# First layer's attention: two heads side by side in the rows of TensorE's array, maxima of two banks in one VectorE operation

**Profiler page.** One profiled execution on the slowest core, in us unless ns is written; L12 is line 12 of the kernel. 1 busy time (PEld: TensorE's weight loads), 2 busy tenths in 40 slices (PEclk: granted clock), 3 DMA queues, 4 the chain that ended last, 5 costly groups with the idle time before them and its releaser, 6 DMA issues. The chain is left out here.

```text
span 3093.6 us, 62146 instructions
## 1 busy us (share of the span) xinstructions
PE 2736.0 (88%) x16018; PEld 1859.1 (60%) x16018; DVE 1977.2 (64%) x4811; ACT 1375.3 (44%) x2157; POOL 1083.4 (35%) x1590
## 2 busy tenths in 40 slices
PE   3649999999999869999574999999999997999984
PEld 2425554555455469999562555555555555999974
DVE  2678888888888513222376777787878773333327
ACT  0316666666666512222360455554555554444431
POOL 1031111111111235540012566666666663555100
PEclk9969999999999979999756999999999998999986
DMA  6844444444444376762592666566666664877439
GB/s 221 261 91 71 71 72 67 74 71 73 71 67 73 58 262 210 213 206 68 144 309 54 146 142 148 133 154 138 145 144 140 148 142 124 233 230 225 123 101 271
DMA packets 501692, 440.40 MB, mean 142 GB/s; under 512 B 115344, under 2 KB 373232, under 8 KB 499312
## 3 DMA queue, kind: packets, MB, share of 16 engines
q1 hardware_dynamic: 455760, 371.24, 51.9%
q0 software_dynamic: 20000, 55.68, 5.1%
q10 hardware_dynamic: 25856, 12.59, 1.4%
HBM read 221.14 MB, written 115.41 MB: 109 GB/s over the span
## 5 line engine op out<-in xcount | busy, mean ns | idle before, releaser
L1524 DVE TENSOR_REDUCE d_maxima<-d_ps_m 128x1 f32<-128x512 f32 x1024 | 676.4, 688 | 106.2 <-PE d_ps_m L1597 96.1
L1489 ACT ACTIVATE d_probs<-d_ps_s 128x1024 f32<-128x1024 f32 x512 | 503.7, 1022 | 369.3 <-PE d_ps_s L1578 369.3
L2126 ACT ACTIVATE d_probs<-d_ps_s 128x512 f32<-128x512 f32 (+1 forms) x704 | 371.6, 559 | 425.0 <-PE d_ps_s L2306 423.6
L1597 PE MATMUL d_ps_m<-d_k,d_q 96*128 96x512 f32 x1024 | 397.8, 433 | 19.6 <-DVE d_ps_o L1505 19.1
L1003 PEld LDWEIGHTS c_ps_y<-c_down,c_hT 128*128 128x128 f32 x3328 | 405.2, 192 | 10.9
L1003 PE MATMUL c_ps_y<-c_down,c_hT 128*128 128x128 f32 x3328 | 405.9, 275 | 0.0
L992 PE MATMUL c_ps_h<-c_xT,c_up 128*128 128x256 f32 x1664 | 401.2, 385 | 0.0
L1027 POOL DMA_INDIRECT routed<-c_y,c_tags x288 | 278.1, 966 | 287.1 <-DVE c_y L1102 212.4
L1457 POOL DMA_INDIRECT slots_in<-d_rows,d_index x128 | 124.5, 972 | 691.0 <-DMA d_rows<-xn 632.0
L1597 PEld LDWEIGHTS d_ps_m<-d_k,d_q 96*128 96x128 f32 x1024 | 196.0, 192 | 275.8 <-DVE d_maxima L1524 220.9
L2306 PE MATMUL d_ps_s<-d_qk 98*128 98x512 f32 (+3 forms) x1024 | 350.2, 394 | 6.1 <-DMA d_qk<-d_mT 6.0
(11 more groups left out here) (285 smaller groups left out, 3536.2 us busy)
## 6 DMA issues: line engine op xcount, KB each, us to landing
d_qk<-d_parts SPq DMA_DIRECT2D x768, 128.0 KB
c_down<-in_down SPq DMA_DIRECT2D x152, 256.0 KB
c_up<-in_up SPq DMA_DIRECT2D x76, 258.0 KB
c_up<-in_up SPq DMA_DIRECT2D x76, 256.0 KB
c_rows<-slots_in SPq DMA_DIRECT2D x144, 132.0 KB, 2.6
d_q<-q SPq DMA_DIRECT2D x128, 128.0 KB
d_rows<-xn SPq DMA_DIRECT2D x256, 64.0 KB
slots_in<-w_pads POOLq DMA_DIRECT2D x9, 1056.0 KB, 6.3
```

Of the source, the lines that this page charges most:

```text
L1489: act.activation(probs[:, offset % PROBS, 2 * pair:2 * pair + 2, 0:wide], pair_scores(kb, pair), ACT.Exp, scale=L.scale).then_inc(exps, 1)
L1524: dve.tensor_reduce(maxima[:, h, qb:qb + 1], ps_m[r][:, :], AX.X, ALU.max).then_inc(drained, 1)
L1597: mm = pe.matmul(bank[:, 0:wide], q[g][0:M_ROW, h, qb * P:(qb + 1) * P], k[g][0:M_ROW, h, 0:wide], start=True, stop=True)
L2126: act.activation(probs[kb][:, i * heads:(i + 1) * heads, :], ps_s[r][:, 0:heads * wide].rearrange("p (h n) -> p h n", h=heads), ACT.Exp, s ...
```

**Timings so far.**

| what | value |
|---|---|
| time, median of 3 runs | 3095.23 us (3093.0 to 3099.82) |
| the profiled execution's own time | 3095.6 us |
| its span in the profile | 3093.6 us |
| busy, TensorE matmul / weight load | 2736.0 / 1859.1 us |
| busy, VectorE / ScalarE / GpSimd | 1977.2 / 1375.3 / 1083.4 us |
| maxima of the first layer, VectorE (L1524) | 676.4 us in 1024 operations |
| exponentials of the first layer, ScalarE (L1489) | 503.7 us in 512 operations |

**Computes.**

```python
xn = _layernorm(x, axis=-1)
q = (xn @ Wq + bq).reshape(16, 512, 16, 8)      # k and v likewise
q = jnp.einsum('bnhe,ei->bnhi', q, Wp)          # k likewise
scores = jnp.einsum('bnhi,bmhi->bnhm', q, k) / math.sqrt(8)
attn = jax.nn.softmax(scores, axis=-1)
s = jnp.einsum('bnhm,bmhe->bnhe', attn, v).reshape(16, 512, 128)
```

**Modification.**

- The four heads of a group become two pairs. The 32 or 34 rows of the first head of a pair lie from partition 0, those of the second from partition 64, and each head's matmul is issued with that place in the array. The zero rows and their clearing are gone.
- The maxima matmuls of a pair fill two neighbouring banks; one VectorE operation reduces both. There are two such buffers (four banks) where there were three banks, and the two kinds of transpose use these buffers in turn as well.
- Scores use three single banks in turn, and ScalarE takes the exponential of one head at a time.
- The two operations that split the maxima move from VectorE to GpSimd.
- Loads of q and k, and the writing of the maxima, are one DMA for each side: eleven loads a unit where there were six, two writings where there was one.
- The multiplication with v stands between the second pair's scores and its maxima.

```diff
     USED = len(L.products) * ROW
-    causal = l == 1
-    LEAD = 2 * TPB if causal else 2 * TPB - 1
-    BANKS = 3
-    TURN = GH
-    TURN_AT, LOAD_AT = (0, 0) if causal else (1, 2)
-    LAG = 2 if causal else 1
+    SIDES, PAIRS, APART = 2, 2, P // 2
+    LEAD = 2 * TPB - 1
+    BANKS, S_BANKS = 2, 3
+    S_BATCH = PER_BATCH * GH
+    TURN = PAIRS
+    TURN_AT, LOAD_AT, LAG = 1, 2, 1
     PROBS = 4
     with ExitStack() as ctx:
         sb, psum, sem = alloc(nc, ctx)
         S = lambda name: L.semaphore(f"d_{name}")
-        q = [sb(f"d{l}_q{g}", [P, GH, SEQ], F32R) for g in range(GROUPS)]
-        k = [sb(f"d{l}_k{g}", [P, GH, SEQ], F32R) for g in range(GROUPS)]
-        v = sb(f"d{l}_v", [P, GROUPS, TPB, GH, VC])
-        probs = sb(f"d{l}_probs", [P, PROBS, GH, SEQ])
-        masked_scores = sb(f"d{l}_masked", [P, BANKS, SEQ])
-        maxima = sb(f"d{l}_maxima", [P, GH, TPB])
-        m_parts = sb(f"d{l}_m_parts", [P, 2, GH, TPB])
-        mT = sb(f"d{l}_mT", [2 * GH * TPB, 2, P])
-        o = sb(f"d{l}_o", [P, SEQ])
-        inv = sb(f"d{l}_inv", [P, 2, TPB, GH])
-        out = sb(f"d{l}_out", [P, TPB, P])
-        ps_s = psum(f"d{l}_ps_s", 4)
-        ps_m = [psum(f"d{l}_ps_m{i}") for i in range(BANKS)]
-        ps_o = psum(f"d{l}_ps_o")
+        q = [sb(f"d0_q{g}", [P, PAIRS, SEQ], F32R) for g in range(GROUPS)]
+        k = [sb(f"d0_k{g}", [P, PAIRS, SEQ], F32R) for g in range(GROUPS)]
+        v = sb("d0_v", [P, GROUPS, TPB, GH, VC])
+        probs = sb("d0_probs", [P, PROBS, GH, SEQ])
+        maxima = sb("d0_maxima", [P, GH, TPB])
+        m_parts = sb("d0_m_parts", [P, SIDES, 2, PAIRS, TPB])
+        mT = sb("d0_mT", [2 * GH * TPB, 2, P])
+        o = sb("d0_o", [P, SEQ])
+        inv = sb("d0_inv", [P, 2, TPB, GH])
+        out = sb("d0_out", [P, TPB, P])
+        ps_s = [psum(f"d0_ps_s{i}") for i in range(S_BANKS)]
+        ps_m = [psum(f"d0_ps_m{i}", PAIRS) for i in range(BANKS)]
+        ps_o = psum("d0_ps_o")
...
-        dispatch_pool, dispatch_act, dispatch_pe, dispatch_dve = dispatch(L, w, sb, ps_m[0], ps_m[1], dispatched)
-        LOADS = len(RUNS[0]) + len(RUNS[1]) + 1
+        dispatch_pool, dispatch_act, dispatch_pe, dispatch_dve = dispatch(
+            L, w, sb, ps_m[0][:, 0:SEQ], ps_m[1][:, 0:SEQ], dispatched)
+        LOADS = SIDES * (len(RUNS[0]) + len(RUNS[1])) + 1
...
+        def s_item(b, offset, h):
+            nb, g, kb, _, _ = at(b, offset)
+            place = GH * (TPB * g + kb) + h
+            if place >= S_BANKS:
+                free = S_BATCH * nb + place - S_BANKS + 1
+            else:
+                free = S_BATCH * (nb - 1) + max(p for p in range(S_BATCH) if p % S_BANKS == place) + 1
+            return S_BATCH * nb + place, place % S_BANKS, free
+        def rows_of(side, first, last):
+            return slice(APART * side + first, APART * side + last)
 
...
                     for dst, src, runs in ((q, L.q, RUNS[0]), (k, L.k, RUNS[1])):
-                        for at, part, count in runs:
-                            rows = src[g * GH:(g + 1) * GH, part:part + count, :, tokens]
-                            sp.dma_start(dst[g][at * ROW:(at + count) * ROW, :, :].bitcast(F32),
-                                         rows.rearrange("h i r t -> (i r) h t")).then_inc(qk_in[g], 16)
+                        for side in range(SIDES):
+                            for at, part, count in runs:
+                                rows = src[g * GH + side:(g + 1) * GH:SIDES, part:part + count, :, tokens]
+                                sp.dma_start(dst[g][rows_of(side, at * ROW, (at + count) * ROW), :, :].bitcast(F32),
+                                             rows.rearrange("h i r t -> (i r) h t")).then_inc(qk_in[g], 16)
...
-                        dst = q[ng][M_ROW:M_ROW + 2, :, :].bitcast(F32)
-                        sp.dma_start(dst.rearrange("part h (t n) -> part (h t) n", n=P), mT[:, ng % 2, :]
-                                     ).then_inc(m_in[ng], 16)
+                        for side in range(SIDES):
+                            dst = q[ng][rows_of(side, USED, USED + 2), :, :].bitcast(F32)
+                            sp.dma_start(dst.rearrange("part h (t n) -> part (h t) n", n=P),
+                                         mT[side * GH * TPB:(side + 1) * GH * TPB, ng % 2, :]).then_inc(m_in[ng], 16)
...
-                if USED < M_ROW:
-                    for g in range(GROUPS):
-                        pool.memset(k[g][0:M_ROW, :, :].bitcast(F32), 0.0).then_inc(cleared, 1)
-                        pool.memset(q[g][0:M_ROW, :, :].bitcast(F32), 0.0).then_inc(cleared, 1)
                 pool.memset(tile_rows[:, :, :, :], 0.0).then_inc(rows_zero, 1)
...
                 for g in range(GROUPS):
-                    pool.memset(k[g][M_ROW:M_ROW + 2, :, :].bitcast(F32), -1.0).then_inc(minus_one, 1)
-                pool.wait_ge(minus_one, GROUPS)
+                    for side in range(SIDES):
+                        pool.memset(k[g][rows_of(side, USED, USED + 2), :, :].bitcast(F32), -1.0
+                                    ).then_inc(minus_one, 1)
+                pool.wait_ge(minus_one, SIDES * GROUPS)
...
-                    nb, g, kb, n, u = at(b, offset)
-                    if causal and inside(n, STEPS):
-                        carried(pool, (exps, 2), (exps, 2 * n + 2))
-                        diagonal = probs[:, offset % PROBS, :, 0:P]
-                        pool.affine_select(out=diagonal, in_=diagonal, compare_op=ALU.is_ge, fill=0.0,
-                                           base=0, pattern=[[0, GH], [1, P]], channel_multiplier=-1
-                                           ).then_inc(selected, 1)
+                    nb, g, kb, _, u = at(b, offset)
+                    _, _, qb, m, mu = at(b, offset + LEAD)
+                    if qb == TPB - 1 and inside(m, STEPS):
+                        if inside(mu - 1, UNITS):
+                            carried(pool, (drained, 1), (drained, item(b, offset, PAIRS - 1)[0] + 1),
+                                    (filled, item(b, offset + 1 - TPB, TURN)[0] + 1))
+                        else:
+                            carried(pool, (drained, 1), (drained, item(b, offset, PAIRS - 1)[0] + 1))
+                        every = maxima[:, :, :].rearrange("p (h s) t -> p s h t", s=SIDES)
+                        pool.tensor_copy(m_parts[:, :, 0].bitcast(F32R), every).then_inc(m_hi, 1)
+                        pool.wait_ge(m_hi, mu + 1)
+                        pool.tensor_tensor(m_parts[:, :, 1].bitcast(F32R), every, m_parts[:, :, 0],
+                                           ALU.subtract).then_inc(m_split, 1)
...
-                    for pair in range(2):
+                    for h in range(GH):
                         if inside(n, STEPS):
-                            act.wait_ge(s_mm, 2 * n + pair + 1)
+                            number, r, _ = s_item(b, offset, h)
+                            act.wait_ge(s_mm, number + 1)
 
                             wait(act, pv, n - PROBS + 1)
-                            wide = SEQ - first(kb)
-                            act.activation(
-                                probs[:, offset % PROBS, 2 * pair:2 * pair + 2, 0:wide],
-                                pair_scores(kb, pair),
-                                ACT.Exp, scale=L.scale).then_inc(exps, 1)
-                        if pair == 0 and kb == LAG and inside(u - 1, UNITS):
+                            act.activation(probs[:, offset % PROBS, h, :], ps_s[r][:, :], ACT.Exp, scale=L.scale
+                                           ).then_inc(exps, 1)
+                        if h == 1 and kb == LAG and inside(u - 1, UNITS):
...
-                    for h in range(GH):
+                    for pair in range(PAIRS):
                         if inside(m, STEPS):
 
-                            number, r = item(b, offset, h)
-                            if qb == 0 and h == 0:
+                            number, r = item(b, offset, pair)
+                            if qb == 0 and pair == 0:
                                 wait(dve, m_split, mu)
-                            if causal:
-                                carried(dve, (filled, 1), (filled, number + 1))
-                                dve.tensor_tensor_reduce(
-                                    masked_scores[:, r, 0:width(qb)], ps_m[r][:, 0:width(qb)],
-                                    w["mask"][:, SEQ - width(qb):SEQ], 1.0, MASKED,
-                                    ALU.add, ALU.max, maxima[:, h, qb:qb + 1]).then_inc(drained, 1)
-                            else:
-                                dve.wait_ge(filled, number + 1)
-                                dve.tensor_reduce(maxima[:, h, qb:qb + 1], ps_m[r][:, :], AX.X, ALU.max
-                                                  ).then_inc(drained, 1)
-                    if qb == TPB - 1 and inside(m, STEPS):
-                        dve.wait_ge(drained, item(b, offset, GH - 1)[0] + 1)
```

(83 more changed lines are left out.)

**Outcome.** Change in run time: +10.5%.

| | before | after |
|---|---|---|
| median of 4 runs | 3096.66 us (3093.0 to 3099.82) | 3421.66 us (3399.5 to 3446.57) |
| ratio, 95% interval | | 1.1054 (1.1005 to 1.1104) |
| span in the profile | 3093.6 us | 3412.9 us |
| mean granted TensorE clock over the span | 0.939 | 0.826 |
| first to last maxima reduction | 843.8 us | 1152.7 us |

The kernel is 10.5% slower. Of the 319 us that the span grew, 309 lie between the first and the last maxima reduction of the first layer.

The account below looks back on a forecast made before the run. VectorE's reductions and TensorE's matmuls were taken to share the limit in the first layer's attention. Per unit 9.6 + 0.8 + 0.8 + 0.7 = 11.9 us against 13.3; 64 units save about 88 us: 3007 us, range 2935 to 3075.

Parts of the forecast that it names:

- all durations were summed at the full clock: First layer's attention: steps of 3.31 us, 13.3 us a unit, taken at full granted clock.
- two heads overlap in the array: Attention matmuls of two heads use different rows and should overlap, so that TensorE falls behind VectorE.
- the strongest way to a slower kernel that was named: Row pairs run one after the other, two buffers stall both engines: step 3.45 us, 3130 us in all; slower overall 0.09.
- the eight matmuls with v: Ground for the overlap: eight v matmuls of 594 ns each finish in 1.05 us in the kernel before.
- the forecast 11.9: Attention unit of four steps: 9.6 reductions, 0.8 copies and division, 0.8 split, 0.7 bubbles, 11.9 us against 13.3.
- The reduction of two banks: VectorE, two reductions merged into one of twice the width: about 1.2 us a pair instead of 1.32.
- VectorE's wait for GpSimd's split of the maxima: VectorE's next unit waits for GpSimd to split the maxima, an estimated 0.8 us a unit.
- The loads, eleven a unit: Eleven loads for six, about 0.4 us issue each, closer to the maxima; landing late would hold the gain near 40 us.
- VectorE's bubbles behind TensorE: Two buffers for three leave about 0.35 us at each of two transposes a unit, 0.7 us together.
- four narrow exponentials: ScalarE, an estimated 0.56 us each, some 2.4 us a step with the copy, off the path.

**Why the prediction was wrong.**

**The direction and the size.** About 3007 us was forecast, 88 us less than before, in a range of 2935 to 3075 us. The kernel took 3421.66 us. The step that failed is one that was taken for granted: all durations were summed at the full clock that the trace of before showed, and a change of the clock was put at nothing, without a reason.

**The main cause is TensorE's clock, which fell with the zero rows left out.** The change takes the zero rows away that filled each matmul to 96 or 98 rows, and puts two heads of 32 or 34 rows side by side. In the attention the granted clock then fell from 1.00 to 0.66 on average, alternating between 2.4 and 1.2 GHz, and a unit of four steps rose from 13.29 to 18.30 us. Filling each side up to 62 and 64 rows again, with zeros in q against -1 in k and nothing else changed, put the clock back to 1.00 and the time to 3110 us: 311 us are these rows. An estimated 33 us of them (64 units x 0.52 us) were won at the same clock, because a unit took 13.54 us where the units at full clock had taken 14.06; most of the rest is the clock. The other way round, the kernel before with its zero rows and their clearing left out and nothing else changed ran at a clock of 0.51 and took 4000 us, 905 us more. In that run TensorE was busy for 600 of 600 us. The other parts of the change did not lower the clock: with the pairs alone undone, one head after the other on 96 and 98 rows, it stayed at 1.00. The rows made the difference although they added nothing to a product: those taken out held zeros in q and k, those put back held zeros in q.

The Trainium skill, page "TensorE: Matmul & The Clock Gate", section "Part 1: The HAM clock gate (the "warmup" mystery)", says that the gate is set by "how busy the PE has been recently", at two levels of 1.2 and 2.4 GHz. The traces agree on the two levels (0.50 and 1.00 of full speed). They do not agree that being busy is enough: 600 us of 600 busy went with 0.51, while 515 of 600 busy with 62 and 64 rows a side went with 1.00. The measurement decides.

**That two heads overlap in the array was right.** Their matmuls start within 10 ns of each other and take 0.50 us together at 2.4 GHz, so the strongest way to a slower kernel that was named, pairs running one after the other, is not what happened. The ground given for it was weak, though: the eight matmuls with v, from which it was concluded, lie in different columns of the array for different heads (`tile_position=(0, 32 * h)`), not in different rows. The Trainium skill, page "TensorE: Matmul & The Clock Gate", section "Part 3: Packing small matmuls — row/col tiling", says that matmuls in different row groups run concurrently, and the trace agrees. But at 32 and 34 rows a pair came only every 0.43 us, and its weights were not loaded ahead; at 62 and 64 rows, where nothing else held them up, pairs came 0.24 to 0.34 us apart. With the clock held, pairs and their loads are worth 103 us: 3213 us with the pairs alone undone, 3110 us with pairs of 62 and 64 rows a side.

**The sum itself was also short, by 1.6 us a unit.** With 62 and 64 rows a side, and so the clock held, a unit took 13.54 us, not the forecast 11.9, so that the change would still have been slightly slower (3110 us, ratio 1.0047). Term by term, from that run: the reduction of two banks took 1.21 us (431.0 / 355), forecast 1.2, right. VectorE's wait for GpSimd's split of the maxima took 0.74 us a unit (32.7 us in 44.3 units), forecast 0.8, right. The loads, eleven a unit, did not come late: VectorE and TensorE show no wait for them beyond 0.5 us in 600. The term that was mis-sized is VectorE's bubbles behind TensorE, put at 0.7 us a unit and only at the two transposes: they took 2.3 us (101.5 / 44.3). The 1.05 us block of v stands ahead of the second pair's maxima matmuls, and VectorE waits for these in every step: 83 of the 101.5 us. The kernel before had this wait already, behind the same block (68.8 us in 600, 1.5 us a unit); the sum left it out. With the block moved behind those matmuls the wait fell to 37.0 us in 600 and the time from 3110 to 3063 us, 1.0% below the kernel before.

**ScalarE does hold TensorE up.** Its four narrow exponentials were taken to be off the path. But four heads share three single score banks, so the fourth has to wait for one to be freed: with 62 and 64 rows a side, its score matmul started up to 0.69 us after the third's, and more than 0.05 us after it in 123 of 177 steps. With v moved that was so in every step, and TensorE's score matmuls waited 54.6 us and their weight loads 216.8 us in 600 for ScalarE to free a bank. Whether this wait is what is left between 12.75 us, the unit of that kernel, and 11.9 us was not tried.

**Open.** At how many rows the clock starts to fall, and whether the maxima or the score matmuls count more, was not tried. Both kernels that lost the clock also alternate between 32 and 34 rows; a kernel with few rows but one number of them would tell whether that plays a part. Why the clock of the full change goes up and down, where it stayed low for most of the stage with one head after the other, is not known either.

**What to carry to other kernels.**

Zero rows in a small matmul are not waste as long as they keep the clock: before taking them out, or after, look at the granted clock of the stretch, not at TensorE's busy share, which read 96% before and 95% after. If rows are packed, try filling each side up to its whole half of the array; here thirty rows a side that add nothing to the product were worth 311 us. With two buffers, put a long block that is not needed at once behind the matmuls that refill them; here that was worth 47 us.

**What was not expected of the hardware.**

- The kernel before, with 32 and 34 rows in place of 96 and 98, ran at 1.2 GHz for nearly the whole stage (0.51 from 300 to 900 us) while the profile shows no idle time of TensorE at all; a mean maxima matmul took 736 ns in place of 422.
- The packed kernel with 32 and 34 rows a side had both levels in turn under the same instructions: 14 units wholly at 2.4 GHz (14.06 us each), 20 wholly at 1.2 GHz (median 21.16 us).
- Weight loads of 32 and 34 rows in the packed kernel began together with their pair (0.25 us of "issue" before them at 2.4 GHz), those of 62 and 64 rows began up to 0.24 us ahead.
